# A selective scan: the second half of dt arrives by broadcast DMA in f32 instead of by a matmul

**Profile.** How to read it: one execution, slowest core, us unless ns; L and a number is a source line. 1 busy time by engine, 2 the same in 40 slices (tenths; PEclk the granted TensorE clock), 3 DMA queues, 4 the chain that set the end, 5 groups by cost and what they waited for, 6 DMA issues and landing times.

```text
span 733.2 us, 15763 instructions; the slowest of 8 cores (726.4 to 733.2 us)
## 1 busy us (share of the span) xinstructions
PE 625.9 (85%) x5106; PEld 336.3 (46%) x5106; DVE 634.0 (86%) x1331; ACT 501.4 (68%) x833; POOL 520.1 (71%) x682
## 2 busy tenths in 40 slices
PE   1626867898998998998989998998989898989998
PEld 0412422244554544554644554454545454435567
DVE  6335998999999999999999999999999997998851
ACT  1343885578685888678776878588777878657732
POOL 3264699867887689867977598758987597766620
PEclk9866997699999999999999999999999999989999
DMA  6352322420234122330434023421333023400000
GB/s 176 81 124 63 57 66 61 77 42 3 74 82 79 26 64 63 72 47 17 108 62 72 18 65 79 71 31 41 87 69 60 15 71 84 80 21 2 1 15 15
DMA packets 61209, 42.89 MB, mean 58 GB/s; under 512 B 26648, under 2 KB 55560, under 8 KB 60104
## 3 DMA queue, kind: packets, MB, share of 16 engines
q1 hardware_dynamic: 57736, 36.81, 23.8%
q10 hardware_dynamic: 2880, 4.56, 2.0%
q0 software_dynamic: 512, 0.53, 0.6%
HBM read 22.40 MB, written 19.40 MB: 57 GB/s over the span
## 4 chain that ended last, share of the span: by engine, by line
PE 54%; DVE 18%; issue 7%; POOL 3%; ACT 2%; another core or an unknown queue 0%; DVEq 0%; ACTq 0%; POOLq 0%
PE Y L1641 12%; PE DT L1616 7%; DVE HR L1296 6%; PE U L1593 5%; DVE V L1286 5%; DVE HR L1278 4%; PE BA L1555 4%; PE DT L1620 4%; PE FA L1420 2%; PE FB L1520 2%; PE BA L1520 2%; POOL V L758 2%; PE BA L1420 2%; PE FB L1420 1%; PE BA L1523 1%
## 5 line engine op out<-in xcount | busy, mean ns | idle before, releaser
L758 POOL TENSOR_TENSOR V<-AR,HR 128x256 f32<-128x256 f32 x510 | 400.4, 792 | 137.6 <-DVE HR L1278 69.6
L1278 DVE TENSOR_TENSOR HR<-V,U 128x256 f32<-128x256 f32 x512 | 211.9, 414 | 25.2 <-PE U L1593 10.3
L820 ACT ACTIVATE AR<-DT,ACOL 128x512 f32<-128x512 f32 x255 | 172.3, 684 | 40.7 <-PE DT L1616 38.6
L1296 DVE TENSOR_TENSOR HR<-V,U 128x512 f32<-128x512 f32 x256 | 173.6, 678 | 0.0
L1641 PE MATMUL Y<-HR,CS 128*32 128x256 f32 x2048 | 152.3, 399 | 0.0
L820 ACT ACTIVATE DT<-DT,ACOL 128x512 f32<-128x512 f32 x159 | 105.0, 661 | 59.8 <-PE DT L1620 58.6
L1593 PE MATMUL U<-RM,LS 32*128 32x256 bf16 x1024 | 103.3, 280 | 35.6 <-DVE HR L1278 32.8
L1616 PE MATMUL DT<-DTR,SEL 128*128 128x512 bf16 x255 | 101.0, 403 | 18.7 <-DVE V L1286 12.7
L1286 DVE TENSOR_TENSOR V<-DT,HR 128x512 f32<-128x512 f32 x159 | 108.3, 681 | 5.5 <-ACT DT L820 5.3
L1620 PE MATMUL DT<-DTR,SEL 32*128 32x512 bf16 x255 | 100.2, 397 | 8.3 <-ACT AR L820 7.1
L820 ACT ACTIVATE ER<-DT,ACOL 128x512 f32<-128x512 f32 x96 | 65.9, 687 | 40.2 <-PE DT L1620 40.2
(11 more groups left out here) (154 smaller groups left out, 827.3 us busy)
## 6 DMA issues: line engine op xcount, KB each, us to landing
RM<-rows_x SPq DMA_DIRECT2D x32, 144.0 KB
RM<-rows_x SPq DMA_DIRECT2D x60, 72.0 KB
rows_x<-HI SPq DMA_DIRECT2D x16, 192.0 KB, 2.3
rows_x<-MID SPq DMA_DIRECT2D x16, 192.0 KB, 2.3
rows_x<-LO SPq DMA_DIRECT2D x16, 192.0 KB, 2.3
LS<-rows_b SPq DMA_DIRECT2D x32, 72.0 KB
LS<-rows_b SPq DMA_DIRECT2D x60, 36.0 KB
W<-in_w ACTq DMA_DIRECT2D x2, 1024.0 KB, 7.5
```

What stands on the lines that cost most here:

```text
L758: tt(V[:, 0, cols], AR[:, T % A_RING, cols], HR[:, (t - 1) % H_RING, 0, cols], ALU.mult).then_inc(v_pool_done, 1)
L820: return nc.scalar.activation(dst, src, func, **kw)
L1278: tt(HR[:, T % H_RING, 0, cols], V[:, 0, cols], u_bank(T, 0)[:, cols], ALU.add).then_inc(h_pool_done if g == 0 else h_done, 1)
L1296: tt(HR[:, t % H_RING, 1], V[:, 1], u_bank(T, 1)[:, :], ALU.add).then_inc(h_done, 1)
```

**Old kernel.**

| what | value |
|---|---|
| time, median of 3 | 733.42 us (732.86 to 733.62) |
| the profiled execution | 734.99 us; span of its slowest core 733.2 us |
| busy PE / DVE / ACT / POOL | 625.9 / 634.0 / 501.4 / 520.1 us |
| DMA | 42.89 MB, 58 GB/s over the span |
| chain that ended last | PE 54%, DVE 18%, issue 7%, POOL 3%, ACT 2% |

**Task.**

```python
x_conv = silu(conv(x_main) + conv_b)
dt = softplus(einsum('bsd,ed->bse', x_conv, W_dt) + b_dt)
def step(h, inp):
    dt_t, xc_t, B_t, C_t = inp
    A_bar = exp(A * dt_t[..., None])
    h = A_bar * h + xc_t[..., None] * B_t[:, None, :]
    y_t = einsum('bdn,bn->bd', h, C_t) + xc_t * Dp
    return h, y_t
y = ys * silu(z)
h = h + einsum('bsd,ed->bse', y, W_out) + residual      # then layer norm and FFN, added to h
```

**Modification.** dt of groups 2 and 3 (the second half) is written in f32 from DVE's result to a DRAM tensor rows_d, [2 units, 2 halves of a unit, 2 sequences, 16 steps, 2 groups, 256 channels]. ACT's queue loads it back, each load broadcasting the 8 KB of one sequence and four steps to 64 partitions (0.5 MB), two loads per four steps, two chunks ahead, into DTW, a ring of four chunks of four steps (32 KB per partition). The second exp reads DTW and writes the DT bank, or DTW in place for evicted steps, of which there are now 15 of 32 instead of 12. The second product of each step, its rows DTR1, its selection matrix and ER go. The dt parts hi, mid, lo, their splits and their writes are cut to the 64 partitions of the first half. The gathers of a unit are two steps of their own; all slot tables are other ones.

```diff
-E_RING = 4
+CHUNK = 4
+D_CHUNKS = 4
+AHEAD = 2
 LORA_ROWS = 4 * S
 WRITES = 2 * PARTS
+NEAR = PH * NB * Q
...
-SP_LATE = {"hi": 22, "mid": 23, "lo": 28, "hi_dt": 28, "mid_dt": 29, "lo_dt": 29, "rows0a": 29, "decay0": 29,
-           "rows0b": 29, "decay1": 29}
-SP_NEXT = {"rows1": 2}
-POOL_EARLY = {"gather": 0, "rs1": 25, "hres0": 26, "hres1": 27, "rs2": 27}
-POOL_LATE = {"w": 14, "r1_xb0": 17, "r1_xb1": 17, "cl0": 18, "cl1": 19, "lo_xb0": 19, "lo_xb1": 21, "r1_dt": 22,
-             "lo_dt": 25}
+SP_LATE = {"hi": 23, "mid": 24, "lo": 25, "wide": 25, "rows0a": 27, "hi_dt": 28, "mid_dt": 29, "lo_dt": 29,
+           "decay0": 29, "rows0b": 29, "decay1": 30}
+SP_NEXT = {"rows1": 0}
+POOL_EARLY = {"gather0": 7, "gather1": 7, "rs1": 25, "hres0": 26, "hres1": 26, "rs2": 28}
+POOL_LATE = {"w": 16, "r1_xb0": 17, "r1_xb1": 17, "cl0": 18, "cl1": 19, "lo_xb0": 20, "lo_xb1": 21, "r1_dt": 23,
...
-PE_DT0 = [5, 7, 6, 6, 7, 6, 6, 6, 7, 6, 7, 6, 6, 6, 5, 6, 6, 8, 7, 5, 6, 6, 6, 7, 5, 6, 6, 6, 6, 6, 6, 7]
-
-PE_DT1 = [4, 6, 4, 4, 5, 4, 4, 4, 4, 3, 4, 4, 4, 3, 4, 4, 3, 5, 4, 4, 5, 5, 4, 5, 4, 4, 5, 4, 5, 4, 4, 5]
...
-EVICTED = [2, 6, 8, 15, 16, 17, 20, 21, 24, 25, 29, 31]
+PE_DT0 = [6, 8, 6, 8, 8, 5, 5, 5, 6, 6, 8, 6, 5, 6, 6, 5, 5, 5, 7, 6, 5, 5, 6, 7, 6, 7, 6, 5, 7, 5, 6, 7]
...
+EVICTED = [1, 2, 4, 8, 16, 17, 18, 21, 22, 23, 24, 25, 26, 29, 31]
...
-        DTR1 = sb("DTR1", [128, PH, Q, D], BF16)
-        SEL1 = sb("SEL1", [128, 128], BF16)
+        DTW = sb("DTW", [128, D_CHUNKS, CHUNK, PH * D])
         AR = sb("AR", [128, A_RING, PH * D])
-        ER = sb("ER", [128, E_RING, PH * D])
...
+        def wide_dt(T):
+
+            return DTW[:, T // CHUNK % D_CHUNKS, T % CHUNK]
+
+        def wide_count(n):
+
+            return (n // 2 + 1) * (PH * 16)
+
         def evicted(T):
             return T % TU in EVICTED
         def decay(T):
-            return ER[:, T % E_RING] if evicted(T) else dt_bank(T)[:, :]
+            return wide_dt(T) if evicted(T) else dt_bank(T)[:, :]
...
-        def load_dt1(queue, par, h):
-
-            for b in range(NB):
-                x = xs[par, NPROD:NPROD + PARTS, h].rearrange("r (g b q) d -> b r g q d", b=NB, q=Q)[b]
-                row = dt_tile(h) + PARTS * b
-                queue.dma_start(DTR1[row:row + PARTS].rearrange("r g q d -> r g (q d)"),
-                                x[:, PH:G].rearrange("r g q d -> r g (q d)")).then_inc(decay1_rows[h], 16)
...
+                        sp.dma_start(xs[par, NPROD + i, h, 0:NEAR],
+                                     part[0:NEAR, XB + h * D:XB + (h + 1) * D]).then_inc(dts_written[par][h], 16)
                 return write
+
+            def write_wide(n, first=False):
+
+                late(sp, None, n, first).after("dve", "dt")
+                for g in range(PH):
+                    rows = slice(NEAR + NB * Q * g, NEAR + NB * Q * (g + 1))
+                    sp.dma_start(ds[n % 2, :, :, :, g].rearrange("h b q d -> (b q) h d"),
+                                 PKDT[rows]).then_inc(wide_written[n % 2], 16)
...
+            write_wide(0, first=True)
             load_rows(0)(0, first=True, q1=FIRST_Q, loaded=first_rows[0])
-            sp.wait_ge(dts_written[0][0], dts_count(0))
-            sp.wait_ge(zeroed_rows, 3)
-            load_dt1(sp, 0, 0)
             sp.wait_ge(decay_rows[0][0], 16 * NB * PARTS)
-            sp.wait_ge(decay1_rows[0], 16 * NB)
...
-            def gather(n, first=False):
-                c = early(pool, "pool", n, first)
-                c.after_previous("pe", "embT")
-                stand(pool, "pool")
-                for h in range(T2):
+            def gather(h):
+
+                def step(n, first=False):
+                    c = early(pool, "pool", n, first)
+                    c.after_previous("pe", "embT")
+                    stand(pool, "pool")
                     nc.gpsimd.indirect_dma_start(
                         out=EMB[:, h, :], out_offset=None, in_=table,
                         in_offset=bass.IndirectOffsetOnAxis(ap=IDX[:, T2 * n + h:T2 * n + h + 1], axis=0),
                     ).then_inc(emb_loaded, 16)
+                return step
...
-                act.wait_ge(dt_ready[1], T)
-                if evicted(T) and T > E_RING:
-                    act.wait_ge(v_done, T - E_RING)
-                f(decay(T), dt_bank(T)[:, :], ACT.Exp, scale=ACOL[:, 0:1]).then_inc(a_ready[1], 1)
+                for b in range(NB):
+                    act.wait_ge(wide_loaded[T // CHUNK % D_CHUNKS][b], (T // CHUNK // D_CHUNKS + 1) * 16)
+                if not evicted(T):
+                    act.wait_ge(a_ready[0], T)
+                f(decay(T), wide_dt(T), ACT.Exp, scale=ACOL[:, 0:1]).then_inc(a_ready[1], 1)
...
+            def load_wide(c, b):
+
+                T = CHUNK * c
+                n, t = divmod(T, TU)
+                h, q = divmod(t, Q)
+                if t == 0 and b == 0:
+                    act.wait_ge(wide_written[n % 2], wide_count(n))
+                if c >= D_CHUNKS and b == 0:
+                    act.wait_ge(v_done, T - CHUNK * (D_CHUNKS - 1) - 1)
+                x = ds[n % 2, h, b, q:q + CHUNK].rearrange("q g d -> (q g d)")
+                rows = slice(N * b, N * (b + 1))
+                act.dma_start(DTW[rows, c % D_CHUNKS].rearrange("p q d -> p (q d)"),
+                              x.unsqueeze(0).broadcast_to([N, CHUNK * PH * D])).then_inc(wide_loaded[c % D_CHUNKS][b], 16)
+
+            for c in range(AHEAD):
+                for b in range(NB):
+                    load_wide(c, b)
...
+                    c, place = divmod(m * TU + t, CHUNK)
+                    if 0 < place <= NB and c + AHEAD < SEQ // CHUNK:
+                        load_wide(c + AHEAD, place - 1)
...
-            def scan_dt(T, e):
+            def scan_dt(T):
                 if T == 0:
                     return
                 n, t = divmod(T, TU)
                 h, q = divmod(t, Q)
-                if e == 0:
-                    if q == 0 or T == 1:
-                        pe.wait_ge(decay_rows[n % 2][h], (n // 2 + 1) * (16 * NB * PARTS))
-                    if T > len(DT) and evicted(T - len(DT)):
-                        pe.wait_ge(a_ready[1], T - len(DT))
-                    elif T > len(DT):
-                        pe.wait_ge(v_done, T - len(DT))
-                else:
-                    if q == 0 or T == 1:
-                        pe.wait_ge(decay1_rows[h], (n + 1) * (16 * NB))
-                    pe.wait_ge(a_ready[0], T)
-                if e == 0:
-                    last = mm(dt_bank(T)[:, :], SEL[:, q, :], DTR0[:, n % 2, h], start=True, stop=True)
-                else:
-                    row = dt_tile(h)
-                    rows = slice(row, row + 32)
-                    last = mm(dt_bank(T)[:, :], SEL1[rows, :], DTR1[rows, :, q, :], start=True, stop=True,
-                              tile_position=(row, 0))
-                last.then_inc(dt_ready[e], 1)
+                if q == 0 or T == 1:
+                    pe.wait_ge(decay_rows[n % 2][h], (n // 2 + 1) * (16 * NB * PARTS))
+                if T > len(DT) and evicted(T - len(DT)):
+                    pe.wait_ge(a_ready[0], T - len(DT))
+                elif T > len(DT):
+                    pe.wait_ge(v_done, T - len(DT))
+                mm(dt_bank(T)[:, :], SEL[:, q, :], DTR0[:, n % 2, h], start=True, stop=True).then_inc(dt_ready, 1)
...
-                for T in due(PE_DT1, now):
-                    scan_dt(T, 1)
                 for T in due(PE_Y, now):
                     scan_y(*divmod(T, TU))
                 for T in due(PE_DT0, now):
-                    scan_dt(T, 0)
+                    scan_dt(T)
...
+    args.append(nc.dram_tensor("rows_d", (2, T2, NB, Q, PH, D), F32, kind="Internal").ap())
```

More of the change, by code:

```diff
@@ L92 @@
[L92 to L98, removed]
@@ new lines @@
+POOL_LATE = {"w": 16, "r1_xb0": 17, "r1_xb1": 17, "cl0": 18, "cl1": 19, "lo_xb0": 20, "lo_xb1": 21, "r1_dt": 23,
+             "lo_dt": 26}
+POOL_BACK = {"rs": 11, "permute": 15}
+POOL_FILL = {"cs1": 6, "cs2": 14, "cs3": 24, "cs0": 29}
+POOL_HALF = {"rs": 26}
+ACT_EARLY = {"embT": 44, "h0": 47}
+ACT_LATE = {"xnT0": 0, "xnT1": 0, "xm0": 6, "xm1": 6, "cv0a": 8, "cv0b": 8, "silu": 17, "dtx": 19, "na": 22, "e": 22,
+            "bc": 26, "cs": 26, "xt": 30, "hi_xb": 31, "ln": 34, "mid_xb": 35, "hi_dt": 45, "mid_dt": 46}
@@ new lines @@
+ACT_BACK = {"yT": 11, "store": 23, "hnT": 29, "hid0": 34, "hid1": 35, "hid2": 37, "hid3": 41, "hid4": 42, "hid5": 45,
+            "hid6": 46, "hid7": 46, "gelu": 48}
+ACT_HALF = {"yT": 43, "hnT": 53}
+DVE_EARLY = {"st1": 50, "ag1": 50, "xa0": 51, "xa1": 51, "st2": 52, "ag2": 53, "xn0": 60, "xn1": 60}
+DVE_LATE = {"carry": 0, "cv1a": 13, "cv1b": 14, "cv2a": 14, "cv2b": 15, "cv3a": 15, "cv3b": 16, "wl": 36, "dt": 42}
+DVE_BACK = {"gate": 3, "h1": 18, "st": 19, "ag": 22, "hn0": 24, "hn1": 24, "columns": 32, "sm": 33, "qm": 53}
@@ L101 @@
 DVE_OUT = {"out": 76}
 DVE_LAST = {"out": 63}
[L103 to L107, removed]
```

(85 more changed lines are left out.)

7 lines of the change are left out of this document (removed), and 6 rows, old and new, of the table PE_BACK.

**Outcome.** Change in run time: +8.5%.

The kernel after took 795.98 us (median of 4 runs, 790.01 to 798.51) against 733.14 us before on the same chip: 1.085 times as long, 95% interval 1.077 to 1.093. That is 63 us more where 11 us less was forecast. Its profiled execution has a span of 796.7 us on the slowest core.

A forecast was written before the change was run, and what follows sets the result against it. The prediction saw DVE and PE near their limits in the scan, with DVE's work ending it once PE was relieved. It summed 733.4 - 17 + 2.5 + 3 to about 722 us, with 704 to 742 us for 8 times in 10.

The forecast's parts named there:

- taking the second dt product off PE: In the scan: 255 matmuls leave PE, 12.5 to 13.6 us of each 85 us; DVE gets 17 us of idle time back.
- The loads keep up: In the scan: a megabyte every four steps, 105 GB/s beside 55 to 62, lands in 7.5 us, two chunks ahead.
- The strongest way to the other side: Broadcast or row loads land late in bursts, ACT stands 0.5 us at each of 64 chunks: 748 us; slower had chance 0.25.
- Three more evicted steps of 32: V of these steps reads both operands from SBUF, 787 instead of 681 ns: 2.5 us more.
- A start 3 us later: Before the first step a megabyte must land; 3 us charged beyond the old loads.
- the chain over the two banks: First exp, second dt product, second exp, V product over the DT banks: claimed gone, with no separate size; ACT waits for a load.

**Why the prediction was wrong.**

The main cause of the 63 us is the broadcast traffic, 64 MB that were not there before: with the same loads, waits and tables but only an eighth of the bytes the kernel took 752.9 instead of 796.0 us, so the bytes cost 43 us. The other 20 us stay without them. About 8 of those are the new tables with their longer evicted list (744.9 us with the old tables and an eighth of the bytes), and 10 to 12 us stay even on the old tables. The new tables are no cause of the loss by bytes: with the old ones and all bytes the kernel took 805.1 us. How much of the 43 us comes by way of PE's clock, which fell with the waits (0.912 in the slowest core, 0.934 with an eighth of the bytes), was not separated. Nor was it whether the loads were held up in a core's own 16 DMA engines or in the memory that they read from; the share of 86 to 88% around the turn speaks for the engines.

**The step that failed first: taking the second dt product off PE was to free 12.5 to 13.6 us per 85 us and give DVE 17 us back.** It was read from the group's busy time, 100.2 us, as if that stood alone. In the trace of the kernel before only 14.7 us of it have no other matmul beside them. With the product cut from 512 to 128 columns in the kernel before, the group's busy time fell by 43 us and the kernel's time by less than 1 us (732.40 against 733.26, interval 0.9967 to 1.0002). The product ran on 32 rows of the array beside the U products on others; the timeline has it from 404.09 us for 0.38 us, with U products from 404.08 to 404.47. Taken away altogether, on the old tables and with an eighth of the broadcast bytes, it left PE busy for 614.7 instead of 625.9 us: 11 us less, over the whole kernel, where the prediction took 12.5 to 13.6 in each 85 us. There was nearly no gain to set against the costs.

**The loads keep up, since 105 GB/s beside 55 to 62 GB/s fit.** This step failed as well, and it is the one that made the loss. The rate was about right (135 GB/s in all over a longer span), and in the middle of a unit the loads do land in time. But the prediction set a rate beside rates, both of them means over 85 us, and priced a load by one that ran before the scan. In 5 us windows the engines were already 42 to 59% busy around the turn of a unit before, in small row transfers at 65 to 85 GB/s. The broadcast needs a share of its own of about 42% in the scan, an estimate: its queue went from 2.0 to 39.1% of the span of 797 us, of which the scan is 709 us. With both the share reaches 86 to 88%; a broadcast load takes up to 16.7 us where 5.2 is the median, a row load of DTR up to 13.8 us, median 4.6 where it was 2.3. In the slowest core PE then stood 24 us ahead of the first dt product for DTR and ACT 22.5 us for DTW, and as both run their lists in order, U and so DVE waited behind: 53.8 us ahead of the HR sums, 10.3 before. Issued in the second and third step of a chunk for the chunk after the next, a load has 6 to 7 steps, 15 to 17.5 us at 2.5 us each, less ACT's lead; one of 16.7 us is late. In every unit but the first the longest load was the one issued in step 1 of the unit, 13.3 to 16.7 us, and ACT waited for it ahead of the exp of step 8. With an eighth of the bytes the loads in that place still took 9.1 to 12.5 us, and were in time. Loads issued earlier were not tried. The Trainium skill, DMA: Bandwidth & Descriptors, section Issuing engines are not separate DMA queues, says that transfers from SP and ACT run on the same 16 engines and interleave; the landing times of both queues agree.

**The strongest way to the other side was named: loads or row loads late in bursts, 748 us.** In kind this is what happened. Its size was wrong: 0.5 us per chunk, spread over 64 chunks, where the loss sits at the turns of the units. In the slowest core the last four steps of the 8 units took 104.5 us instead of 72.1, which is 2 to 8 us in each unit but the last. (Its own sum is off too: 64 times 0.5 us on top of 722 us is 754 us, as 748 leaves out the costs of 2.5 and 3 us.)

**Three more evicted steps of 32 cost 2.5 us, 24 times 0.106 us.** Mis-sized: V took 203.6 us instead of 183.8, so 20 us of DVE. The mean of an evicted V went from 787 to 931 ns, with or without the traffic (936 ns), but is 791 ns again with the old tables and list, and 801 ns with the new list in the kernel before. So neither reading DTW nor the list by itself makes it longer, but where the new tables put it: at steps 24 and 26 it took 1.5 and 1.9 us on average, beside POOL's splits and residual sums. The V that read the PSUM bank ran beside POOL's operations too and took at most 0.69 us. The Trainium skill, SBUF — State Buffer, section SBUF: two separate sides, says that a DVE operation with two SBUF inputs and one of GpSimd that reads SBUF lock each other out for a whole instruction; the V of 2.33 us beside POOL operations of 1.20 us and of two that took 1.85 us agrees. These 20 us are not 20 us of time: with an eighth of the bytes and steps 24 and 26 read from the PSUM bank V fell by 16 us, but the time went from 752.9 to 760.5 us, as PE's next dt product then waited for the bank.

**A start 3 us later.** The first sum starts at 60.0 instead of 59.3 us, and the first four steps take 19.8 instead of 14.5 us: about 6 us in the slowest core in place of 3.

The prediction also counted as gone the chain over the two banks, in which the second exp waits for the second product. Neither that nor the product showed as a gain in time: the best form, old tables and an eighth of the bytes, is still 1.1 to 1.6% slower than before. What makes these last 10 us is not settled. About 2 are the zeroing of the load buffer, which only that experiment has. Even a load of 64 KB took up to 11.9 us, 3.0 in the median, and kept ACT waiting for 12.7 us in six places in its slowest core, so lateness is part of it; whether that is all was not separated. Nor was it tried whether fewer bytes at the turns alone, or smaller packets of the same bytes, would do.

**What to carry to other kernels.**

- Before a matmul group's busy time is counted as a gain, look in the timeline whether it runs beside others on other rows of the array; PE's busy time as a whole falls by what stood alone, here by some 11 of 100 us, and the kernel's time did not fall at all.
- Judge the room for new DMA traffic in windows of a few us where the old traffic is densest, by the share of the engines and not by GB/s: 59% busy at 75 GB/s leaves little for 105 GB/s more. Size the prefetch for the landing time in that window, here 13 to 17 us where the median is 5.2 (not tried here).
- A decay that leaves PSUM early frees a bank but makes its reader a two-SBUF operation; look which POOL operations such a step will stand beside (0.68 us at best, 2.33 at worst here). The list alone, changed without its leads, cost 29 us.

**What the runs showed of the hardware.**

- Products on different 32-row parts of PE run side by side: four U products, recorded from 404.08 to 404.47 us, cover in full a dt product of 0.38 us on other rows. Of 100.2 us of such dt products only 14.7 us stand alone in the trace.
- A stall on one engine costs PE its clock. In the kernel after PE was busy for 0.33 us between 505 and 510 us, and the granted clock of the next 5 us is 0.51 of 2.4 GHz, its 1.2 GHz level for nearly all of them. The mean clock of the slowest core fell from 0.953 to 0.912, and PE's other groups grew: the 240 products BA<-W,HH went from 383 to 414 ns. So PE was busier (637.8 against 625.9 us) with 255 products fewer; where those products kept their 383 ns, on the old tables with an eighth of the bytes, it was busy for 614.7 us.
- 64 MB of loads that nobody reads, 105 GB/s of a core's 16 engines, made the kernel before 13% slower; of the 96 us, some 31 are ACT's waits for the buffer of these loads.
- A load of 512 KB by broadcast took 5.2 us in the median and up to 16.7 us in the bursts of small row transfers; one of 64 KB took 3.3 us in the median and up to 12.5 us there.
